# Throwaway products on TensorE in three waits of a four-layer kernel

**Profile.** How to read it: one execution, slowest core, us unless ns; L and a number is a source line. 1 busy time by engine, 2 the same in 40 slices (tenths; PEclk the granted TensorE clock), 3 DMA queues, 4 the chain that set the end, 5 groups by cost and what they waited for, 6 DMA issues and landing times. The chain is left out here.

```text
span 931.7 us, 19063 instructions
## 1 busy us (share of the span) xinstructions
PE 823.1 (88%) x7050; PEld 433.6 (47%) x7050; DVE 657.8 (71%) x1090; ACT 517.4 (56%) x1067; POOL 393.5 (42%) x580
## 2 busy tenths in 40 slices
PE   4784699999999999999985899999769999899995
PEld 2441133333333333333323577777545666566663
DVE  2897989989999999999504689989736332355553
ACT  2661178888888888888883445555323221222221
POOL 4672022222222222222222487776641740466663
PEclk9896599999999999999986999999978999999998
DMA  4299211122222222220014100000007510222210
GB/s 149 89 191 398 52 35 39 34 42 41 45 44 44 44 45 44 44 44 11 10 29 124 30 24 25 24 2 1 1 1 261 177 57 23 69 57 58 63 53 7
DMA packets 52228, 58.93 MB, mean 63 GB/s; under 512 B 11910, under 2 KB 33550, under 8 KB 52076
## 3 DMA queue, kind: packets, MB, share of 16 engines
q1 hardware_dynamic: 46076, 47.67, 19.6%
q0 software_dynamic: 3456, 6.34, 2.3%
q10 hardware_dynamic: 2608, 3.74, 1.3%
HBM read 36.19 MB, written 24.84 MB: 66 GB/s over the span
## 5 line engine op out<-in xcount | busy, mean ns | idle before, releaser
L644 DVE TENSOR_REDUCE b_mx<-b_mb 128x2 f32<-128x1024 f32 (+2 forms) x288 | 336.7, 1219 | 34.4 <-PE b_mb L769 30.7
L734 ACT ACTIVATE b_probs<-b_st 128x512 f32<-128x512 f32 (+1 forms) x512 | 262.9, 572 | 77.3 <-PE b_st L788 74.5
L808 PE MATMUL b_acc<-b_probs,b_Vq 128*32 128x256 f32 (+1 forms) x2560 | 182.0, 372 | 8.1 <-ACT h_raw L718 6.5
L694 POOL TENSOR_SCALAR_AFFINE_SELECT b_probs<-b_probs 128x512 f32<-128x512 f32 x128 | 80.3, 634 | 212.6 <-ACT b_probs L734 192.3
L769 PE MATMUL b_mb<-b_KS,b_QS 48*128 48x128 bf16 (+3 forms) x1152 | 118.7, 288 | 20.2 <-DVE b_mx L644 12.0
L788 PE MATMUL b_st<-b_QS,b_KS 51*128 51x512 bf16 (+3 forms) x768 | 125.2, 332 | 1.0 <-ACT b_probs L730 0.6
L808 PEld LDWEIGHTS b_acc<-b_probs,b_Vq 128*32 128x32 f32 x2560 | 56.8, 109 | 83.2 <-issue 51.1
L769 PEld LDWEIGHTS b_mb<-b_KS,b_QS 48*128 48x128 bf16 x1152 | 42.4, 97 | 110.5 <-issue 69.2
L788 PEld LDWEIGHTS b_st<-b_QS,b_KS 51*128 51x128 bf16 x768 | 42.6, 95 | 63.3 <-ACT b_probs L734 36.4
L1968 ACT ACTIVATE e_sg<-e_pG 128x512 f32<-128x512 f32 x38 | 22.7, 597 | 74.9 <-PE e_pG L1949 74.9
L1989 DVE TENSOR_TENSOR e_h<-e_sg,e_pU 128x512 f32<-128x512 f32 x38 | 26.1, 688 | 48.0 <-PE e_pU L1951 48.0
(11 more groups left out here) (210 smaller groups left out, 1368.4 us busy)
## 6 DMA issues: line engine op xcount, KB each, us to landing
q_stacks<-a_parts SPq DMA_DIRECT2D x24, 256.0 KB, 8.6
k_stacks<-a_parts SPq DMA_DIRECT2D x24, 256.0 KB, 7.6
b_QS<-q_stacks SPq DMA_DIRECT2D x32, 192.0 KB, 3.7
b_KS<-k_stacks SPq DMA_DIRECT2D x32, 192.0 KB, 4.7
sorted_in<-in_pads SPq DMA_DIRECT2D x1, 2470.0 KB, 10.6
e_xin<-sorted_in SPq DMA_DIRECT2D x38, 65.0 KB, 1.9
attended<-h_raw SPq DMA_DIRECT2D x60, 36.0 KB
h_num<-attended SPq DMA_DIRECT2D x32, 64.0 KB, 2.3
```

The lines of the kernel that those rows point to most:

```text
L644: dve.tensor_reduce(out, bank[:].rearrange("q e (b k) -> q e b k", b=many), AX.X, ALU.max) \
L694: gp.affine_select(out=diag, in_=diag, compare_op=ALU.is_ge, fill=0.0, base=0, pattern=[[0, 4], [1, P]], channel_multiplier=-1).then_inc(s ...
L734: act.activation(out[:, 2 * ps[0] + e, 512 - w:512], st[n % SBANKS][:, 0:w], ACT.Exp, scale=QSCALE).then_inc(s_exp, 1)
L808: ins = pe.matmul(acc[32 * n:32 * n + 32, a:b], Vq[u % 2][:, j, n, :], probs[g % PBUFS][:, n, a:b], start=(j == 0 and h == 0), stop=(j == ...
```

**Timings so far.**

| | before |
|---|---|
| median of 3 runs | 927.21 us (926.82 to 930.52) |
| profiled execution | 933.43 us, span 931.7 us |
| TensorE (PE) busy | 823.1 us, 88% of the span |
| VectorE (DVE) busy | 657.8 us, 71% |
| ScalarE (ACT) busy | 517.4 us, 56% |
| GpSimd (POOL) busy | 393.5 us, 42% |
| mean granted TensorE clock | 0.939 |

**Reference program.**

```python
x = x + _L0_attn_ref(_layernorm(x), qw, kw, vw, ow)      # causal softmax attention, RoPE, 16 heads of 8
x = x + _L0_ffn_ref(_layernorm(x), gate_w, Wu, Wv, Wo)   # 8 experts of rank 32, the best two weighted
x = x + _L1_attn_ref(_layernorm(x), in_proj_weight, in_proj_bias, out_w, out_b)
        # linear attention over the 4 batch entries: relu(q), relu(k), cosine weights, kv, 1/max(den, 1e-3)
x = x + _L1_ffn_ref(_layernorm(x), router_w, up_w, gate_w, down_w, shared_up_w, shared_gate_w, shared_down_w)
        # top-1 of 8 experts (the eighth routes nowhere) plus a shared expert, hidden size 512
```

**Patch.** Six products of 512 columns in bf16 are issued after the attention's last product, into a bank of PSUM that nobody reads any more. In the middle layers a helper `spin` issues f32 products of 512 columns from weights that are loaded already: two before the first projection's wait, eight before the first transposes' wait, seven before the last chunk's third transposes. Their results are overwritten or never read.

```diff
@@ -819,6 +819,8 @@
                             unit(*of)
                         else:
                             values(*of)
+                for _ in range(6):
+                    pe.matmul(mb[0][:, 0, :], identb[:], maskb[:].rearrange("p a b -> p (a b)"), start=True, stop=True)
 
 
 def head_sums():
@@ -1383,7 +1385,14 @@
             def _(pe):
                 pe.wait_ge(s_w, mw.count)
 
+                def spin(bank, times):
+                    for _ in range(times):
+                        pe.matmul(flat(bank), Win[:, 0, :], sums[:].rearrange("p n f -> p (n f)"), start=True,
+                                  stop=True)
+
                 def project1(c):
+                    if c == 0:
+                        spin(UV[1], 2)
                     pe.wait_ge(s_att, c + 1)
                     if c < 3:
                         if c:
@@ -1396,6 +1405,7 @@
 
                 def transpose1(c):
                     if c == 0:
+                        spin(UV[1], 8)
                         pe.wait_ge(s_cst, 4)
                     pe.wait_ge(s_nm[0], c + 1)
                     reached(pe, s_swt, c * 2)
@@ -1500,6 +1510,8 @@
                     ins.then_inc(s_p3, 1)
 
                 def transpose3(c):
+                    if c == CH - 1:
+                        spin(A[0], 7)
                     pe.wait_ge(s_nm[2], c + 1)
                     reached(pe, s_yt, c + 3, CH)
                     if c >= CH - 2:
```

**Outcome.** The edit hardly moved the run time (-0.27%).

| | before | after |
|---|---|---|
| median | 927.45 us (926.68 to 930.52, 20 runs) | 924.61 us (922.31 to 929.11, 20 runs) |
| profiled execution | 933.43 us, span 931.7 us | 928.16 us, span 926.4 us |
| mean granted TensorE clock | 0.939 | 0.962 |
| TensorE busy | 823.1 us | 827.6 us |

The ratio is 0.9973, with a 95% interval of 0.9961 to 0.9985: 2.8 us faster by the medians, 0.3%.

A forecast was written before the change was run, and what follows sets the result against it. TensorE waits for other engines, so only half-clock work on the path can be won. Entry 2.5 us won, last turn zero: 927.2 - 2.5 = 924.7 us, range 920.5 to 929.0.

The forecast's parts named there:

- The clock is held at the entry: Middle layers' entry: six products end before the stage opens, two run at full clock, projection takes about 1.05 us, not 2.05.
- The price of a fallen clock at the entry: Middle layers' entry, clock already fallen: two products 3.8 us, eight up to 15, kernel near 932 us; chance of slower 0.09.
- The entry's two terms: Middle layers' entry: eight products end 1.4 us late, less 0.4 for faster transposes; 3.5 us won behind; net 2.5 us.
- The eight are too many: Before the entry's first transposes: eight products (7.5 us) end near 506.4, 1.4 us after the transposes began before.
- The last turn: Last chunk: seven products begin at half clock, transposes about 2 us late, repaid by full-clock transposes and logits; net zero.
- the sum: Whole kernel: 2.5 us won at the middle layers' entry and zero in the last turn, 927.2 - 2.5 = 924.7 us.

**Why the prediction was right in its sum and wrong in some steps.**

The kernel became 2.8 us faster (924.61 us, ratio 0.9973, 0.9961 to 0.9985); 924.7 was predicted. The main cause is the entry of the middle layers: throwaway products hold TensorE's clock at full through two waits, and the first chunk's transposes, `up` products and logits, which were on the path, no longer run at half clock. From attT's start (GpSimd's first work in the stage, ahead of the first projection) to the first down product (the one that closes the first chunk's routing) it takes 20.84 us instead of 23.31, 2.47 us less. With the entry's products alone the ratio to the kernel before was 0.9955 (0.9939 to 0.9972), with the last turn's alone 1.0002 (0.9982 to 1.0022).

**The clock is held at the entry: right.** The prediction said that the six small products fill the gap to the stage's opening, so that the next two and the first projection run at full clock. They did: granted clock 1.00 from 490 to 510 us, where it had been 0.50 from 495 to 515; the projection took 1.05 us instead of 2.05. With the six left out the two products took 2.68 us instead of 1.96 and the projection 1.92, and 1.66 of the 2.47 us were lost. With the eight left out the clock fell in the wait for y (the layer norm's output, which the transposes read), the four records of `up` took their old 3.76 us, and the time was that of before (ratio 1.0000, 0.9979 to 1.0021).

**The price of a fallen clock at the entry: too high, as far as it was tested.** For that case the prediction gave 3.8 us for the two products, up to 15 us for the eight and about 932 us for the kernel. With the six small products left out the clock did fall, while the two ran, but they took 2.68 us, the clock was back at about 495.6 us, 0.3 us into the eight, and these took 7.20 us instead of 7.03. The kernel took 925.23 us, still under the time before (ratio 0.9978, 0.9956 to 0.9999).

**The entry's two terms: wrong sizes that cancelled.** The prediction let the eight products push the transposes' end 1.0 us later than before and counted 3.5 us won behind them. Measured from attT's start, the copy behind the transposes came when it had before (10.14 us after, 10.16 before): the projection's output came 0.66 us earlier, not 0.5, and a product cost 0.86 us, not 0.94 (16 records from 497.48 to 504.35), because a record's modelled end overlaps the next. And behind them 2.45 us were won, not 3.5: the way from the copy to the logits shrank from 4.27 to 2.64 us, but the routing that follows is VectorE's, with a tanh on ScalarE, and only 0.62 us of waiting went from it (the tanh had stood in ScalarE's order behind an activation that waited for an `up` product at half clock), and 0.20 us from the way to the down product. Half-clock time saved on TensorE counts only as far as TensorE is the one waited for.

**The eight are too many: as predicted, and on the path.** They end 1.26 us after y is ready. With six instead of eight the transposes began right behind y, still at full clock (0.63 us), and the first down product came 1.10 us sooner. Over 12 runs that is inside the noise (ratio 0.9967, against 0.9973 with eight), so it is shown by one trace of each kernel and not by time.

**The last turn: net zero was right by time, not by mechanism.** The prediction had the projection of the last turn (project3) run at half clock and the seven products behind it begin at half clock and cost what they win. With the last turn's products alone project3 did find half clock, and the clock came back faster than forecast: the seven took 6.79 us, against 6.17 at full clock. They ended 1.06 us after y was ready, so that the transposes came 1.01 us later than before and not 2, and from the transposes to the next stage 1.32 us were won and not 2 (3.15 us instead of 4.47). The turn, from project3 to the next stage, was 0.31 us shorter. In both profiles of the whole change project3 ran at full clock (1.16 us, before 2.07), and the turn was 1.81 us shorter. Of that 0.91 us is project3's own, and the rest comes of the seven: the same 1.32 us won behind the transposes, less 0.4 us that they cost, as they end 0.48 us after y is ready (690.79 + 1.65 = 692.44, transposes at 692.92). The times show none of it: with the seven the ratio was 0.9973, with the entry's products alone 0.9955, and the intervals overlap.

Project3 ran at half clock in the two profiles without the seven and in one of the six with them, and at full clock in the other five. The seven need not be what decides this, since they come behind project3. The traces sort by something earlier. In all eight profiles the clock fell ahead of the last chunk's second transposes, which start 16.8 to 16.9 us before project3. By the granted clock, this fall came 0.44 to 0.51 us before these transposes in the three profiles in which project3 found half clock, the one with the seven among them, and 0.81 to 1.59 us before them in the five others. That it is the cause is not shown.

**What the sum left out.** It treated the stretch between the entry and the last turn as rigid. In the first profile of the whole change it was (170.23 us, before 170.19). In the second, and with the entry's products alone, the clock fell anew at the first down product, which took 3.68 and 3.27 us instead of 2.05, and 1.7 and 1.3 us of the entry's win were given back. This happened in two of the five profiles in which the entry's transposes ran at full clock and in none of the three in which they ran at half; whether the change brings it about is open. By stages the first profile of the whole change wins 4.3 us and the second 2.6 (2.47 + 1.81, less 1.68 in the second), and the medians lie near the lower figure. That the sum came out to 0.1 us is luck: terms of wrong size cancelled, and 12 further runs of the same kernel had a median of 925.85 us.

The profiled executions of before and after differ by 5.3 us of span. 1.1 us of that stood at attT's start already, and 0.94 us of it at the attention's first evacuation (122.81 us before, 121.87 after), where no code differs. The start of attT varies more than this because the clock falls near the attention's end in some executions. In the execution before it fell at about 470.7 us, behind a wait of 0.86 us (PEclk is the third column from the end):

```profile
465.00:470.00 5.00, 4.81 (x62) 1.67 (x54) 0.00 (x0) 4.34 (x11) 1.88 (x4) 1.00 0.00 0
470.00:475.00 5.00, 3.75 (x30) 1.09 (x34) 0.00 (x0) 3.30 (x8) 1.35 (x3) 0.57 0.18 30
475.00:480.00 5.00, 4.31 (x42) 1.33 (x38) 0.00 (x0) 3.38 (x8) 1.12 (x2) 0.74 0.00 0
```

With the entry's products alone the same work ran some 2 us earlier, behind the same wait of 0.86 us, and at full clock throughout:

```profile
465.00:470.00 5.00, 4.14 (x53) 1.34 (x45) 0.00 (x0) 4.12 (x11) 1.65 (x3) 1.00 0.11 16
470.00:475.00 5.00, 4.08 (x50) 1.54 (x46) 0.00 (x0) 4.54 (x11) 1.85 (x3) 1.00 0.07 14
```

From one evacuation of the values (ScalarE) to the next this stretch took 9.29 us in the first (469.77 to 479.06) and 6.73 us in the second (467.65 to 474.38). It took 9.30 us in the first profile of the whole change and 9.26 with the last turn's products alone, and 6.73 in the four others: this fall, which no code of the change precedes, is worth 2.6 us, as much as the entry's win, and it is no part of the difference between the profiles of before and after.

The Trainium skill ("TensorE: Matmul & The Clock Gate", section "What's actually happening") states that the number of slow products at a kernel's start differs from run to run of one kernel. The traces here show the like in the middle of a kernel: identical code took 2.05 us at the first down product in one profile of the whole change and 3.68 us in the other.

**What to carry to other kernels.**

A wait of TensorE costs twice where its clock falls: once as a wait, and again as half-clock work behind it. Throwaway products are worth trying where that work is on the path, as it was at this entry (2.47 us). Size them to end just before the awaited data (six products instead of eight brought the first down product 1.10 us sooner in the trace), and bridge every gap up to the real work, the one between two stages too (the six small products there: 1.66 us). Judge such a change by stretches of several traces between fixed points, since the clock falls elsewhere in some executions and not in others, and one such fall (2.6 us in the attention) is worth as much as the change.

**What the runs showed of the hardware.**

The clock fell after short waits. Before, TensorE's last values product ended at 492.90, and the stretch from 490 to 495 averaged 0.96, which puts the fall at about 494.6, 1.7 us later (0.96 x 5 us = 4.8 us, as full time t and half time 5 - t gives t = 4.6). With the six small products left out it fell at about 492.2 in the stretch from 490 to 495 (0.72, the same way), while TensorE was at work on the two products behind the wait. It was back at about 495.6 (0.94 from 495 to 500), 0.3 us into the eight, and then held through them.

The clock fell ahead of the second transposes of the last chunk in all eight profiles (they took 1.11 to 1.12 us instead of 0.66), in a wait of about 2.5 us, the same length each time. The fall ahead of project3, in a wait of 1.51 us, came in three profiles of eight, that at the first down product in two, and that in the attention, at a wait of 0.86 us, in three.
